# Attention scores of a later tile issued in parts between the chunks of the output projection

**Trace summary.** One profiled execution on the slowest core, in us unless ns is written; L12 is line 12 of the kernel. 1 busy time (PEld: TensorE's weight loads), 2 busy tenths in 40 slices (PEclk: granted clock), 3 DMA queues, 4 the chain that ended last, 5 costly groups with the idle time before them and its releaser, 6 DMA issues. The chain is left out here.

```text
span 226.7 us, 7641 instructions
## 1 busy us (share of the span) xinstructions
PE 173.9 (77%) x3175; PEld 125.2 (55%) x3175; DVE 155.8 (69%) x345; ACT 93.9 (41%) x170; POOL 91.3 (40%) x88
## 2 busy tenths in 40 slices
PE   0089598679999788998836898988888415999990
PEld 0064544224545543444425887977887304899990
DVE  1879697826546559997999989798554353677860
ACT  2572013326334313105112665787772012777740
POOL 2500344042244403899783333434005730054554
PEclk9999859969999969999995999999997855999997
DMA  6808389999999980000000000007910112230000
GB/s 239 348 3 243 137 317 428 421 416 431 392 338 302 187 136 0 0 3 0 7 1 3 3 6 3 6 3 278 422 52 13 50 36 61 60 87 26 23 19 7
DMA packets 12289, 31.19 MB, mean 138 GB/s; under 512 B 1360, under 2 KB 8530, under 8 KB 9952
## 3 DMA queue, kind: packets, MB, share of 16 engines
q1 hardware_dynamic: 11376, 29.54, 37.8%
q0 software_dynamic: 736, 1.07, 1.5%
q10 hardware_dynamic: 144, 0.11, 0.2%
HBM read 27.17 MB, written 4.00 MB: 137 GB/s over the span
## 5 line engine op out<-in xcount | busy, mean ns | idle before, releaser
L338 POOL TENSOR_TENSOR r<-r 128x512 f32<-128x512 f32 x16 | 20.3, 1271 | 47.9 <-DVE r L584 47.8
L583 DVE TENSOR_TENSOR r<-ps,con 128x1024 f32<-128x1024 f32 x16 | 19.5, 1218 | 8.7 <-PE ps L839 5.5
L397 POOL DMA_INDIRECT out<-r,token x15 | 14.7, 979 | 25.7 <-DVE token L805 24.2
L428 ACT COPY r<-ps 128x1024 f32<-128x1024 f32 x8 | 8.1, 1013 | 34.8 <-PE ps L832 34.8
L363 POOL TENSOR_TENSOR r<-r,small 128x1024 f32<-128x1024 f32 x8 | 15.3, 1918 | 16.6 <-DVE small L690 16.6
L490 ACT COPY r<-ps 64x512 f32<-64x512 f32 x32 | 18.5, 578 | 5.5 <-PE ps L1026 5.0
L339 POOL TENSOR_TENSOR r<-r 128x512 f32<-128x512 f32 x16 | 20.4, 1272 | 0.0
L584 DVE TENSOR_TENSOR r<-ps,con 128x1024 f32<-128x1024 f32 x16 | 19.4, 1213 | 0.0
L839 PE MATMUL ps<-cxT,wk 128*128 128x512 f32 x32 | 18.8, 716 | 0.0
L1148 PE MATMUL ps<-r 128*128 128x128 f32 x120 | 17.6, 294 | 1.3 <-ACT r L522 1.3
L1076 PE MATMUL ps<-wo,xnT 128*128 128x128 f32 x128 | 17.7, 296 | 0.0
(11 more groups left out here) (168 smaller groups left out, 337.4 us busy)
## 6 DMA issues: line engine op xcount, KB each, us to landing
r<-in_w SPq DMA_DIRECT2D x16, 1024.0 KB, 8.3
r<-in_fw SPq DMA_DIRECT2D x2, 2048.0 KB, 10.3
sorted_x<-rows SPq DMA_DIRECT2D x1, 2423.5 KB, 21.0
r<-sorted_x SPq DMA_DIRECT2D x15, 65.5 KB, 1.8
x<-in_x SPq DMA_DIRECT2D x1, 512.0 KB, 3.9
cx<-in_ctx SPq DMA_DIRECT2D x1, 512.0 KB, 5.4
cxT<-in_ctxT SPq DMA_DIRECT2D x1, 512.0 KB, 6.2
wk<-in_wk SPq DMA_DIRECT2D x1, 512.0 KB, 6.8
```

What stands on the lines that cost most here:

```text
L338: nc.gpsimd.tensor_tensor(dst(n, 2 * c), rc[r][:, 0], rs[r][:, 1], ALU.subtract)
L583: nc.vector.tensor_tensor(rc[r].rearrange("p o (b s) -> p (o b) s", s=S), src, over(cos, 16), ALU.mult)
```

**Old kernel.**

| | before |
|---|---|
| median of three runs | 233.82 us |
| the profiled execution's own time | 228.47 us |
| its span in the trace | 226.7 us |
| TensorE matmuls busy | 173.9 us (77%) |
| TensorE weight loads busy | 125.2 us (55%) |
| VectorE busy | 155.8 us (69%) |
| ScalarE busy | 93.9 us (41%) |
| GpSimd busy | 91.3 us (40%) |
| granted TensorE clock over the span, share of full | 0.912 |

**Computes.**

```python
def _L1_xattn_ref(q, k, v, wq, wk, wv, wo):
    H, DH, W = (16, 64, 32)
    ...
    scores = jnp.einsum('bhqd,bhkd->bhqk', qh, kh) * DH ** (-0.5)
    ...
    scores = jnp.where(window_mask, scores, -1e+30)
    probs = jax.nn.softmax(scores, axis=-1)
    out = jnp.einsum('bhqk,bhkd->bhqd', probs, vh)
    out = out.transpose(0, 2, 1, 3).reshape(b, l, H * DH)
    return out @ wo.T
...
    x = x + _L1_xattn_ref(_layernorm(x, axis=-1), ctx_1024, ctx_1024, ...)
    x = x + _L1_ffn_ref(_layernorm(x, axis=-1), ...)
```

**Modification.** In rounds 1 to 4 the projection of tile t-1 and the scores of tile t+3 are one sequence: two of the eight projection chunks, a quarter of the scores, and so on. The last quarter of the scores stands behind the last two chunks. The transpose of tile t-2's rows, which stood between the two, now stands behind both. The wait for the score banks moves ahead of the projection chunks. The arithmetic is the same.

```diff
+            def score_chunk(t, c):
+                for o in range(2):
+                    for h in range(4):
+                        q, m = slice(32 * h, 32 * h + 32), (t % 4) * P
+                        for u in range(2):
+                            ins = mm(ps[64 * u:64 * u + 64, h, c * S:c * S + S], qr[q, 2 * c + o, t * P + u * S:t * P + u * S + S],
+                                     kr[q, t // 4, 2 * c + o, m + u * S:m + u * S + S], start=(o == 0), stop=(o == 1))
+                return ins
...
+            def project_and_score(t, later):
+
+                begin_project(t)
+                begin_scores(later)
+                for c in range(HG - 1):
+                    project_chunks(2 * c, 2 * c + 2)
+                    score_chunk(later, c)
+                project_chunks(6, 8).then_inc(att1_ready, 1)
+                score_chunk(later, 3).then_inc(s1_ready, 1)
...
                 turn_probabilities(t)
-                if t >= 1:
+                if t == 0:
+                    scores(3)
+                elif t + 3 < NT:
+                    project_and_score(t - 1, t + 3)
+                else:
                     project_out(t - 1)
                 if t >= 2:
                     turn_row_norm(t - 2)
-                if t + 3 < NT:
-                    scores(t + 3)
```

More of the change, by code:

```diff
@@ L1005, in queries, with begin_scores @@
                 project(unit, wq, xnT)
-            def scores(t):
+            def begin_scores(t):
                 pe.wait_ge(rot_done, 3 * HG if t < NT // 2 else 4 * HG)
@@ L1010, in scores @@
                     pe.wait_ge(s1_read, t)
-                for c in range(HG):
[L1012 to L1017, removed]
+            def score_chunk(t, c):
[6 more added lines that the diff above has]
+                return ins
+            def scores(t):
+                begin_scores(t)
+                for c in range(HG):
+                    ins = score_chunk(t, c)
                 ins.then_inc(s1_ready, 1)
@@ L1069, in ranks, with begin_project @@
                 return mm(ps[:, bank, c:c + tiles * E1], ones[:], base[:, 0:tiles * E1], start=False, stop=True)
-            def project_out(t):
+            def begin_project(t):
                 pe.wait_ge(o1T_ready, 2 * t + 1)
@@ L1074, in project_out, with project_chunks @@
                 pe.wait_ge(o1T_ready, 2 * t + 2)
-                for c in range(8):
+            def project_chunks(a, b):
+                for c in range(a, b):
                     ins = mm(ps[:, 6, 0:D], o1T[:, c], wo[:, c * D:c * D + D], start=False, stop=(c == 7))
-                ins.then_inc(att1_ready, 1)
+                return ins
+            def project_out(t):
+                begin_project(t)
+                project_chunks(0, 8).then_inc(att1_ready, 1)
+            def project_and_score(t, later):
+                begin_project(t)
+                begin_scores(later)
[4 more added lines that the diff above has]
+                score_chunk(later, 3).then_inc(s1_ready, 1)
             pe.wait_ge(xnT_ready, 3)
```

**Estimate beforehand.** The changed rounds were taken as bound by a loop between TensorE and ScalarE through `attend`. Delays of 2.1 to 3.9 us, less about 1 us from pauses, gave 1 to 3 us slower: 235.5 us, range 231.0 to 238.5 us.

**Outcome.** Change in run time: +1.5%.

The changed kernel takes 234.05 us (median of five runs, 233.54 to 235.69) against 230.96 us of the kernel before on the same chips (five runs, 229.84 to 233.9). The ratio is 1.0154, with a 95% interval of 1.011 to 1.0199. By these ratios the change costs about 1.8 to 3.6 us, 0.8 to 1.5% of some 231 us. Some executions of either kernel are a few microseconds slower than most, and the ratios leave them out, so the second one is larger than that of the medians of all its runs (232.73 and 231.61 us, 1.1 us apart).

The account below looks back on a forecast made before the run.

Parts of the forecast that it names:

- There is no idle stretch of TensorE to fill: Round 3, ahead of `attend`: TensorE and ScalarE arrive almost together, so the scores have no idle time to fill.
- The row transpose behind all the scores costs 0.5 us a round: Rounds 2 to 4: the transpose starts near 145.93 instead of 144.34 in round 3, so `attend` starts 0.5 us later.
- The scores ahead of the projection's end use up its 1.14 us of slack: Changed rounds: three quarters of the scores, 1.19 us, stand ahead of the projection's end, which had 1.14 us of slack.
- Changes of matmul shape cost 0.1 to 0.6 us a round, and round 1 loses half of what the others do: Six more shape changes cost 0.1 to 0.6 us a round; round 1 loses half of the 0.6 to 1.1 us elsewhere.
- The delays of `attend` add up to 2.1 to 3.9 us over the four rounds: Rounds 1 to 4: 0.6 to 1.1 us in rounds 2 to 4, half in round 1, 2.1 to 3.9 us in all.
- Spreading the short matmuls gives back about 1 us: Pauses put down to issue, 1.04 us in round 2 and 0.80 us in round 4, may give back about 1 us.
- Nothing later in the loop takes the loss back: The loop after the changed rounds has no slack that takes back the delay of `attend`.

Follow-up runs that it names:

- the second one: Second comparison: the changed kernel and the kernel before, both run once more with no edit; ratio 1.0077 (1.0042 to 1.0113), 232.73 against 231.61 us.

**Why the prediction was right, and where two of its terms were too small.**

The prediction said slower by 1 to 3 us, with 235.5 us as the likeliest time, and the kernel became slower: 234.05 us against 230.96 us in the first comparison (ratio 1.0154, 1.011 to 1.0199), 232.73 against 231.61 us in the second (1.0077, 1.0042 to 1.0113). The likeliest time itself was 1.45 us too high, as the forecast was added to 233.82 us, the median of three runs, while five runs of the kernel before had 230.96 us and 25 had 231.61 us.

**Main cause.** In the rearranged rounds the product of probabilities and values (`attend`) starts 5.01 to 5.05 us behind the first projection chunk in rounds 2 to 4, instead of 3.77 to 3.78 us in the rounds without a pause before it, because ScalarE, whose copies it needs, now waits 0.75 to 0.79 us for the projection and 0.41 us for the transposed rows. With the pauses left out, this is 4.48 us over the four rounds in the first pair of traces; 2.72 us came back from pauses of TensorE that went away, so rounds 1 to 4 lasted 28.87 us instead of 27.11 us. (The three pauses show 2.14 us as idle time, which the profile counts from a modelled end of the matmul before.)

- *There is no idle stretch of TensorE to fill: right.* In round 3 of the kernel before, TensorE's scores and ScalarE's copies ended within 0.1 us of each other ahead of `attend`, and a delay of either showed.
- *The row transpose behind all the scores costs 0.5 us a round: right.* With that move alone, in the kernel before, `attend` started at 4.28 us instead of 3.78 us. With the transpose put back ahead of the last scores in the changed kernel it started at 4.50 us instead of 5.01 us.
- *The scores ahead of the projection's end use up its 1.14 us of slack: right.* Three of four score parts, 1.19 us, stand there, and what came on top of them showed as ScalarE's wait.
- *Changes of matmul shape cost 0.1 to 0.6 us a round, and round 1 loses half of what the others do: too small.* The interleaving cost 0.72 to 0.73 us in the undisturbed rounds, and round 1, which has no row transpose, lost 0.73 us (4.34 us instead of 3.61). With the first three quarters of the scores in one run, four changes fewer and the same scores in front, `attend` started 0.45 us earlier: 0.11 us a change, six of them ahead of the projection's end. Six such changes and the 0.05 us by which 1.19 us exceed the slack make the 0.72 to 0.73 us. The Trainium skill, "TensorEngine Tiling (Array Packing)", section "Key Properties", says that changing the tiling mode drains TensorE. The traces agree in that a change costs time, about 0.11 us; the drain itself has no row in them.
- *The delays of `attend` add up to 2.1 to 3.9 us over the four rounds: too small by this term.* They were 4.48 us.
- *Spreading the short matmuls gives back about 1 us: too small.* It gave back 2.72 us in the first pair of traces. The pauses stand at fixed matmuls of the list, and their lengths vary: 0.30, 1.04 and 0.80 us in one execution of the kernel before, 0.58, 1.59 and 0.43 us in another. The list of waits of the changed kernel has no pause in these rounds, and a second execution lost 0.45 and 0.59 us in two of them. With 96 score matmuls in one run, a pause of 1.32 us stood where that second execution had 0.27 us.
- *Nothing later in the loop takes the loss back: right.* Rounds 5 and 6 took 12.62 us instead of 12.08 us.

So the net came out near the forecast because two terms were too small in opposite directions, and that is luck in part: what came back varies from execution to execution. The rounds account for 1.76 us in the first pair of traces and 1.15 us in the second (29.96 against 28.81 us), while the two comparisons of times gave about 3.6 and 1.8 us by their ratios; no run shows that the rest belongs to the change. The 3.07 us ahead of the rounds in the first pair stand in front of everything that was changed, and their like varies: four traces of the two kernels start the rounds anywhere from 121.25 to 124.32 us. The stage of the experts, where the instructions are the same, took 36.86 and 37.31 us in two traces of before and 38.75 and 38.02 us in two after, with granted clocks of 0.92, 0.91, 0.85 and 0.90, as the windows of the first pair show:

```profile
189.84:226.70 36.86, 30.92 (x254) 29.93 (x254) 22.33 (x73) 19.82 (x42) 14.68 (x15) 0.92 0.15 39
```

```profile
195.15:233.90 38.75, 32.83 (x254) 31.68 (x254) 22.41 (x73) 20.03 (x42) 14.68 (x15) 0.85 0.14 37
```

The lines are of before and after, and their columns are the stretch, its length, the busy time of TensorE, its weight loads, VectorE, ScalarE and GpSimd, the granted clock (the seventh value behind the stretch), and the DMA share and rate. In the first pair the granted clock rose from half to full 3.8 us into this stage before the change and 8.4 us into it after: a group of eight matmuls takes 2.04 to 2.08 us at half clock and 1.06 us at full, and the third group took 1.16 us before and 2.08 us after. Whether the order in the rounds sets when the clock rises here stays open. A kernel with only the row transpose moved had 38.80 us and 0.85 there, and was not measurably slower (ratio 1.0022, 0.997 to 1.0075). Moving the transpose back in the changed kernel shortened rounds 1 to 4 to 27.76 us, but not the measured time (ratio to before 1.0087, 1.0039 to 1.0135), with 39.34 us in this stage.

**What to carry to other kernels.**

Before work is slid in front of a result that another engine waits for, read that result's slack from the timeline (here 1.14 us) and add to the inserted work the changes of matmul shape (here 0.11 us each). A small step that sits on the same loop, as the row transpose does, should keep its place when the larger ones around it are rearranged: it cost 0.50 us a round for a matmul of 0.27 us. Price vanished pauses from more than one execution, since here their lengths changed from run to run.

**What had not been expected of the hardware.**

The pauses put down to issue stand at the same matmuls in both traces of the kernel before. From the first to the second lie 254 matmuls (52 + 155 + 47) with a weight load each, and from the second to the third 380, close to two and three times 127. The Trainium skill, "Runtime: NRT & Kernel Launch", section "Instruction fetch mechanics", says that instructions are fetched in blocks of 256 and that crossing into a new block is mostly hidden. The spacing is close to that (127 matmuls with their loads are 254 instructions), while the pauses of 0.30 to 1.59 us in runs of short matmuls were not hidden.

The traces tie the pauses to the fetch. Their DMA records hold packets of 16,384 bytes on a queue of kind `instruction`, and each of the ten pauses that the seven traces put down to issue in rounds 1 to 4 ends 1.2 to 1.4 us behind the end of such a packet. The one of 1.04 us, for example, ended at 140.78 us, behind a packet that ran from 138.54 to 139.47 us. In the first trace of the changed kernel, which has no such pause, the latest packet had ended at least 1.3 us before at each of the places, 127 matmuls apart, at which pauses stand or could stand in these rounds. This fits the spreading: a run of 128 short matmuls passes in 1.59 us, while these packets started 3.3 to 4.6 us apart in the kernel before. No run changed the fetch itself.
